# Sixteen weight-block magnitudes: rounded down to powers of two per partition, spread by a bfloat16 product, and taken earlier in VectorE's slot

## The chip, the cores and the metric

The kernel runs on one core of a Trainium2 chip. Its engines are TensorE (PE in the profile), VectorE (DVE), ScalarE (ACT), GpSimd (POOL) and SyncE (SP), which issues the DMAs. The metric is the device time of one execution in microseconds, the median of several runs: before the change 503.26 us over three runs (503.25 to 504.53).

## The reference

A Flamingo block: gated cross-attention and then a gated feed-forward layer with ternary weights and 8-bit activations. What matters for this change is the attention half.

```python
qp = q @ Wq.T                                   # q is the layernorm of x, 8 x 100 x 1024
k, v = jnp.split(latent_kv @ Wkv_expand.T, 2, axis=-1)
attn = softmax(where(causal, qh @ kh.T / sqrt(64), min))      # 16 heads of 64
x = x + tanh(g_xattn) * ((attn @ vh) @ Wout.T)
wq_scale = 1 / clip(mean(abs(w)), 1e-5)         # w1 and w2 of the FFN: round, clip to -1..1
x = x + tanh(g_ffn) * bitlinear(gelu(bitlinear(layernorm(x), w1)), w2)
```

Wq and Wout are 1024 x 1024. The host cuts each into eight blocks of 128 partitions by 1024 elements. They aren't multiplied in float32: each is scaled by a power of two and split into two float16 halves, high and low, and three float16 products replace the float32 one. The power of two comes from the largest magnitude of the block over all 128 partitions.

## The kernel before, in words

There are 16 such blocks, called jobs: job 0 to 7 are blocks of Wq, 8 to 15 (`KC + o`) blocks of Wout. Each goes through five steps.

1. `largest(job)` on VectorE: one reduce over 1024 elements gives each partition's largest magnitude in `wm` (line 786). A multiply of the identity by it (line 787) writes a 128 x 128 diagonal matrix, `peaks`, in `region_d`, and raises `peaks_made`.
2. The "M" unit on TensorE: a product of all ones with that diagonal (line 1189) gives every partition all 128 magnitudes. In float32 one such product shows as two MATMUL records.
3. `scale(job)` on VectorE: a reduce over the 128 columns (line 794) gives the block's maximum on every partition in `wg`. `power_below` raises it to at least a tiny number and cuts it to its exponent bits (lines 798 and 799), and then come the reciprocal (line 805) and the factors in `wi` and `ws`. For Wout blocks one of them is a two-input product with the gate (line 813).
4. `split_hi(job)` on ScalarE writes the high half (line 603).
5. `split_lo(job)` on VectorE writes the low half (line 819). It raises `w_lo`, which the products of TensorE and SP's next load of that buffer wait for.

The order is written out by hand in slots. The attention has 32 groups (`NGROUP`), one per slot s; each engine runs a loop over s with its own list of work per slot, and the engines meet through semaphores. In slot s VectorE does: reciprocal of the sums of group s-1 (line 949), minimum over the scores of group s (line 956, which reads `pair` in even slots and `bank` in odd ones), clips of feed-forward weight tiles to -1..1 (line 887), low half of the attention output (`attn_low`, odd slots, line 941), copies of V (`copy_v`, line 881), `scale` of the job of slot s-1, `largest` of the job of slot s, `split_lo` of the job of slot s-3, sums of weight tiles (line 893). Jobs 2 to 7 have their `largest` in slots 0, 4, 8, 12, 16 and 20, jobs 8 to 15 in slots 9, 11, ..., 23. `copy_v` stands in slots 3, 7, 11, 15, 19, 23 and 27.

TensorE in slot s: scores of groups s and s+1 (even s), the M unit of the job of slot s-1, the products K, Q and V of the next pair of heads (lines 1193, 1169 and 1199), transposes of the probabilities (line 1236), and in even slots the weighing of V (line 1249). ScalarE in slot s: four exponentials (line 663), sign of weight tiles (line 619), copies of K and Q (lines 612 and 614), copy of the transposed probabilities (line 678), high half of the attention output (line 684), `split_hi`. GpSimd in slot s: one multiply per group (line 553), which starts when the reciprocal is there, and from slot 15 on two or three roundings of weight tiles to integers (line 512), each of which frees one of the four stage buffers that SP's loads fill. The loads of Wout blocks stand in SP's list at slots 9, 11, ..., 23.

## Time and profile before

| what | value |
|---|---|
| median of three runs | 503.26 us |
| the profiled execution, its own time | 505.9 us |
| its span, first to last instruction | 504.1 us |
| TensorE matmul busy | 445.6 us (88%), 2950 instructions |
| VectorE busy | 293.4 us (58%), 600 instructions |
| ScalarE busy | 250.6 us (50%) |
| GpSimd busy | 169.3 us (34%) |
| mean granted TensorE clock | 0.965 |
| chain of waits, shares of the span | TensorE 56%, VectorE 17%, DMA 7%, GpSimd 6%, ScalarE 6%, issue 6% |

The busy shares are means over stages that differ. The slotted attention runs from about 52 us to 240 us, then come the output projection, the feed-forward layer and its output. Out of the 40 slices of 12.6 us in the profile, VectorE's busy digits are 8 and 9 in those from about 139 us to 202 us (slices 12 to 16), twice as high as over most of the rest. That stretch holds slots 15 to 25. Slot 16's minimum starts at 143.31 us, slot 20's at 168.28 us, slot 24's at 193.26 us: 25.0 us for four slots, with the same work in each four. In a row of the timeline the duration stands second; an instruction's end is seen some 0.07 us later than the next one on its engine can start, so the spacing of two starts is what one costs.

### The profile page before, as it was taken

The numbers are of one execution on the slowest core, as the hardware profiler recorded it, in microseconds if no ns is written. First come the engines' busy times: TensorE is split into PE (matmuls) and PEld (weight loads), VectorE is DVE, ScalarE is ACT, GpSimd is POOL, SyncE is SP. The second block draws the span as 40 slices with busy tenths as digits, with TensorE's granted clock in tenths as the row PEclk, the third lists the DMA queues.
The fourth block names the chain that finished last, engine by engine and source line by source line (L and its number), as shares of the span: only waits on it lengthen the run. The fifth ranks groups of instructions, "written<-read, shape, count | busy, mean of one in ns | idle before, by whom it ended". The sixth has DMA issues, their size and how long they took to land.

```text
span 504.1 us, 8053 instructions
## 1 busy us (share of the span) xinstructions
PE 445.6 (88%) x2950; PEld 270.8 (54%) x2950; DVE 293.4 (58%) x600; ACT 250.6 (50%) x572; POOL 169.3 (34%) x156
## 2 busy tenths in 40 slices
PE   0578999998979798988999997998996999999997
PEld 0356565766756565755556653444442346565553
DVE  2596785759698888822215712886884774211221
ACT  3454766676758587856287932663673331000000
POOL 1220021201269596911000001679667784000000
PEclk9995999999999999889999997999898899999999
DMA  7950477786169766787398602557967984210011
GB/s 221 293 229 6 161 285 249 294 302 252 42 214 332 284 238 226 250 295 263 87 336 297 201 0 85 166 136 185 244 198 188 220 161 96 79 49 33 35 40 46
DMA packets 51752, 92.19 MB, mean 183 GB/s; under 512 B 29664, under 2 KB 31712, under 8 KB 51584
## 3 DMA queue, kind: packets, MB, share of 16 engines
q1 hardware_dynamic: 51712, 91.67, 57.4%
q8 instruction: 24, 0.39, 0.3%
q14 instruction: 16, 0.13, 0.1%
HBM read 81.82 MB, written 3.28 MB: 169 GB/s over the span
## 4 chain that ended last, share of the span: by engine, by line
PE 56%; DVE 17%; DMA 7%; POOL 6%; ACT 6%; issue 6%; SPq 1%; ACTq 0%; POOLq 0%; DVEq 0%
PE pair L1169 21%; PE pair L1367 16%; PE pair L1330 5%; PE pair L1199 4%; DMA region_c<-ctx_t 3%; POOL region_i L512 2%; POOL region_i L532 2%; DVE wm L786 2%; PE bank L1249 2%; DVE region_w L819 2%; PE pair L1193 2%; DVE region_w L887 2%; DMA stage<-w 1%; DMA region_h<-region_c 1%; DVE h_part L1050 1%
## 5 line engine op out<-in xcount | busy, mean ns | idle before, releaser
L1330 PE MATMUL pair<-region_w,region_q 128*128 128x512 fp8e4 (+1 forms) x448 | 95.7, 398 | 10.5 <-ACT region_aw L732 6.7
L512 POOL TENSOR_SCALAR region_i<-stage,wtot 128x1024 int16<-128x1024 f32 x64 | 75.5, 1189 | 54.7 <-DVE wtot L912 29.3
L1169 PE MATMUL pair<-region_x,region_w 128*128 128x400 f16 x384 | 71.9, 342 | 6.7 <-ACT region_h L612 4.8
L553 POOL TENSOR_TENSOR region_q<-region_q,srcp 100x400 f32<-100x400 f32 x32 | 38.1, 1190 | 117.6 <-DVE srcp L949 117.6
L1330 PEld LDWEIGHTS pair<-region_w,region_q 128*128 128x128 bf16 (+1 forms) x448 | 40.4, 102 | 60.8 <-issue 10.3
L1169 PE MATMUL pair<-region_aw 128*128 128x400 f16 x384 | 68.4, 338 | 3.2 <-DVE region_aw L941 3.2
L1169 PEld LDWEIGHTS pair<-region_x,region_w 128*128 128x128 f16 x384 | 37.4, 100 | 37.9 <-ACT region_h L612 8.4
L1169 PEld LDWEIGHTS pair<-region_aw 128*128 128x128 f16 x384 | 37.5, 99 | 30.9 <-issue 3.9
L631 ACT ACTIVATE region_i<-stage 128x1024 bf16<-128x1024 f32 x45 | 47.6, 1059 | 4.0 <-DMA stage<-w 2.4
L619 ACT ACTIVATE region_w<-region_i 128x1024 fp8e4<-128x1024 int16 x32 | 33.6, 1061 | 28.3 <-POOL region_i L512 28.2
L1136 DVE TENSOR_TENSOR region_q<-pair,region_q 128x384 f32<-128x384 f32 (+1 forms) x16 | 9.2, 573 | 62.7 <-PE pair L1367 59.0
L1367 PE MATMUL pair<-region_aw,region_w 128*128 128x416 bf16 x256 | 45.2, 339 | 0.0
L1050 DVE TENSOR_REDUCE h_part<-region_aw 128x1 f32<-128x1024 f32 x25 | 30.4, 1214 | 25.3 <-ACT region_aw L732 25.3
L732 ACT ACTIVATE region_aw<-pair,row 128x1024 f32<-128x1024 f32 x25 | 27.7, 1109 | 34.2 <-PE pair L1330 34.2
L1367 PE MATMUL pair<-region_h,region_w 128*128 128x384 bf16 x256 | 42.3, 326 | 0.0
L1193 PE MATMUL pair<-region_c,region_w 128*128 128x400 f32 x64 | 25.8, 551 | 16.2 <-DMA region_c<-ctx_t 16.2
L1367 PEld LDWEIGHTS pair<-region_aw,region_w 128*128 128x128 fp8e4 x256 | 25.0, 98 | 19.9
L1367 PEld LDWEIGHTS pair<-region_h,region_w 128*128 128x128 fp8e4 x256 | 24.8, 98 | 16.2
L532 POOL TENSOR_SCALAR region_i<-region_aw,row 128x1024 int16<-128x1024 f32 x25 | 30.7, 1238 | 5.9 <-DVE row L1059 4.6
L1199 PE MATMUL pair<-region_w,region_c 128*100 128x128 f32 x256 | 29.7, 275 | 0.0
L663 ACT ACTIVATE region_q<-pair,least 100x100 f32<-100x100 f32 x64 | 21.2, 343 | 16.5 <-DVE least L956 16.4
L1199 PEld LDWEIGHTS pair<-region_w,region_c 128*100 128x100 f32 x256 | 28.2, 167 | 0.8
(150 smaller groups left out, 663.7 us busy)
## 6 DMA issues: line engine op xcount, KB each, us to landing
stage<-w SPq DMA_DIRECT2D x120, 512.0 KB, 4.7
region_w<-wq SPq DMA_DIRECT2D x8, 512.0 KB, 4.6
region_w<-wout SPq DMA_DIRECT2D x8, 512.0 KB, 5.7
region_w<-x_tok SPq DMA_DIRECT2D x8, 400.0 KB
region_x<-x_t SPq DMA_DIRECT2D x4, 800.0 KB, 5.8
region_w<-wkv SPq DMA_DIRECT2D x8, 256.0 KB, 4.4
out_t<-region_q SPq DMA_DIRECT2D x8, 208.0 KB, 1.9
out_t<-region_q SPq DMA_DIRECT2D x8, 192.0 KB, 1.9
```

Source lines behind the costliest of these rows:

```text
L512: nc.gpsimd.tensor_scalar(wint[:, int_slot(t), :], stage_tile(n), wtot[:, p // 2, 2:3], 0.0, ALU.mult, ALU.add).then_inc(w_int, 1)
L532: nc.gpsimd.tensor_scalar(hint[:, c % 2], h_rows[:, t % 2, c, :], row[:, 8, t:t + 1], 0.0, ALU.mult, ALU.add).then_inc(h_int, 1)
L553: nc.gpsimd.tensor_tensor(sm[:, g % NSM], sm[:, g % NSM], srcp[:, g % 2, :].to_broadcast([S, HB, S]), ALU.mult).then_inc(normed, 1)
L619: nc.scalar.activation(quantised_tile(t), wint[:, int_slot(t), :].rearrange("p (k m) -> p k m", k=KC), ACT.Sign, saturate=False).then_inc( ...
L631: nc.scalar.activation(wint[:, 0, :].bitcast(BF16), stage_tile(n), ACT.Abs, accum_out=wsum[:, p // 2, i:i + 1]).then_inc(abs_done, 1)
L732: nc.scalar.activation(h_rows[:, t % 2, c, :], pair[i % 2][:, :], ACT.Gelu, scale=row[:, 6, t:t + 1])\
L1050: last = nc.vector.tensor_reduce(h_part[:, t % 2, c:c + 1], h_rows[:, t % 2, c, :], AX.X, ALU.max, apply_absolute_value=True)
L1169: last = nc.tensor.matmul(out, wk[a], xk[b], start=(k == first and n == 0), stop=(k == final and n == 2))
L1193: last = nc.tensor.matmul(bank[u % 3][:, 0:HALF], w[:, k, :], ctx_sb[:, k, t], start=(k == 0), stop=(k == LC - 1))
L1199: last = nc.tensor.matmul(bank[u % 3][0:S, b * P:(b + 1) * P], ctx_sb[:, k, n * S:(n + 1) * S], w[:, LC + k, :], start=(k == 0), stop=(k = ...
L1330: last = nc.tensor.matmul(out[g * REST:g * REST + w, :], x, w1_q[:, j:j + 4, kk, :], start=(kk == 0), stop=(kk == KC - 1))
L1367: last = nc.tensor.matmul(bank[(2 + u) % 4][:, 0:(CUT, WIDE)[half]], w2_q[:, o, kk, :], hq[half][:, kk, :], start=(kk == 0), stop=(kk == F ...
```

## The change

The rounding down to a power of two (`power_below`) moves from `scale` to `largest`. It is applied to each partition's own maximum in `wm` and no longer to the block's maximum in `wg`. The maximum of 128 powers of two is the power of two of the maximum, so the factors are the same. A power of two is exact in bfloat16, so the diagonal is now written in bfloat16 from the bfloat16 identity, and the M unit is a bfloat16 product with new bfloat16 ones. The diagonal has two buffers, taken in turn (`AT[job] % 2`), where it had one. The float32 diagonal and product stay for one other unit, the magnitudes of the context and of V's weights (`v_magnitudes`, `MAX_V`).

In the slot loop of VectorE, `largest` moves from behind `scale` to behind the clips and ahead of `attn_low`, `finish_scale`, `copy_v`, `attn_scale` and `scale`. GpSimd writes one more constant at the start.

```diff
+        peaks_b = region_d[:, 0:P].bitcast(BF16).rearrange("p (r m) -> p r m", r=2)
+        ones_b = sb("ones_b", [P, P], BF16)
...
+            pool.memset(ones_b[:], 1.0).then_inc(pool_own, 1)
             pool.memset(ones[:], 1.0).then_inc(consts_made, 1)
-            pool.wait_ge(pool_own, 4)
+            pool.wait_ge(pool_own, 5)
...
+            def power_below(v):
+                link(nc.vector.tensor_scalar(v, v, TINY, None, ALU.max))
+                link(nc.vector.tensor_scalar(v.bitcast(I32), v.bitcast(I32), EXPONENT, None, ALU.bitwise_and))
+
             def largest(job):
                 raw, _, arrived, value = job_data(job)
                 dve.wait_ge(arrived, value)
-                link(nc.vector.tensor_reduce(wm[:, job:job + 1], raw, AX.X, ALU.max, apply_absolute_value=True))
-                nc.vector.tensor_scalar(peaks[:, 0, :], ident[:], wm[:, job:job + 1], None, ALU.mult)\
-                    .then_inc(peaks_made, 1)
+                v = wm[:, job:job + 1]
+                link(nc.vector.tensor_reduce(v, raw, AX.X, ALU.max, apply_absolute_value=True))
+                power_below(v)
+                nc.vector.tensor_scalar(peaks_b[:, AT[job] % 2], ident_b[:], v, None, ALU.mult).then_inc(peaks_made, 1)
...
             def scale(job):
                 find_peak((job, "M", 0), job, 1)
                 g = wg[:, job:job + 1]
-                power_below(g)
                 link(nc.vector.reciprocal(ws[:, job:job + 1], g))
...
                     if by_dve(t):
                         clip_tile(t)
+                if s in job_slot:
+                    largest(job_slot[s])
                 if s >= 5 and s % 2 == 1:
                     attn_low((s - 5) // 2)
...
                 if s - 1 in job_slot:
                     scale(job_slot[s - 1])
-                if s in job_slot:
-                    largest(job_slot[s])
...
                 elif kind == "M":
                     pe.wait_ge(peaks_made, COPIED[c, kind, half])
-                    count = 2 if c == NJOB else 1
-                    last = nc.tensor.matmul(bank[u % 3][:, 0:count * P], ones[:], region_d[:, 0:count * P],
-                                            start=True, stop=True)
+                    if c == NJOB:
+                        last = nc.tensor.matmul(bank[u % 3][:, 0:2 * P], ones[:], region_d[:, 0:2 * P],
+                                                start=True, stop=True)
+                    else:
+                        last = nc.tensor.matmul(bank[u % 3][:, 0:P], ones_b[:], peaks_b[:, AT[c] % 2], start=True, stop=True)
```

VectorE in slot 15, before, from the minimum to the low half of job 5 (L786 and L787 are `largest`, L941 `attn_low`, L909 to L912 the scale of w1, L881 `copy_v`, L819 `split_lo`):

```order
L956 TENSOR_REDUCE least<-bank 100x4
L941 SCALAR_TENSOR_TENSOR region_aw<-bank,ws,region_aw 128x400
L909 TENSOR_SCALAR wtot<-pair 128x1
L911 RECIPROCAL wtot<-wtot 128x1
L912 TENSOR_SCALAR wtot<-wtot 128x1
L881 COPY region_h<-pair 100x512 x2
L786 TENSOR_REDUCE wm<-region_w 128x1
L787 TENSOR_SCALAR region_d<-ident,wm 128x128
L819 SCALAR_TENSOR_TENSOR region_w<-region_w,ws 128x1024
```

The same place after the change, where the lines are three to eight higher (L794, L787, L788 and L796 are `largest`, L944 `attn_low`, L884 `copy_v`, L822 `split_lo`):

```order
L959 TENSOR_REDUCE least<-bank 100x4
L794 TENSOR_REDUCE wm<-region_w 128x1
L787 TENSOR_SCALAR wm<-wm 128x1
L788 TENSOR_SCALAR wm<-wm 128x1
L796 TENSOR_SCALAR region_d<-ident_b,wm 128x128
L944 SCALAR_TENSOR_TENSOR region_aw<-bank,ws,region_aw 128x400
L912 TENSOR_SCALAR wtot<-pair 128x1
L914 RECIPROCAL wtot<-wtot 128x1
L915 TENSOR_SCALAR wtot<-wtot 128x1
L884 COPY region_h<-pair 100x512 x2
L822 SCALAR_TENSOR_TENSOR region_w<-region_w,ws 128x1024
```

`largest` has gone ahead of the attention's low half and of both copies of V, and has two more instructions. In slots 19 and 23 it is the same, without the scale of w1 and with a clip behind the minimum.

VectorE in slot 17 before, from the clip to the next slot's reciprocal (L794 to L814 are `scale` of job 6):

```order
L887 TENSOR_SCALAR region_w<-region_i 128x1024
L941 SCALAR_TENSOR_TENSOR region_aw<-bank,ws,region_aw 128x400
L794 TENSOR_REDUCE wg<-pair 128x1
L798 TENSOR_SCALAR wg<-wg 128x1
L799 TENSOR_SCALAR wg<-wg 128x1
L805 RECIPROCAL ws<-wg 128x1
L807 TENSOR_SCALAR wi<-wg 128x1
L814 TENSOR_SCALAR ws<-ws 128x1
L786 TENSOR_REDUCE wm<-region_w 128x1
L787 TENSOR_SCALAR region_d<-ident,wm 128x128
L949 RECIPROCAL srcp<-ssum 100x4
```

The same place after:

```order
L890 TENSOR_SCALAR region_w<-region_i 128x1024
L794 TENSOR_REDUCE wm<-region_w 128x1
L787 TENSOR_SCALAR wm<-wm 128x1
L788 TENSOR_SCALAR wm<-wm 128x1
L796 TENSOR_SCALAR region_d<-ident_b,wm 128x128
L944 SCALAR_TENSOR_TENSOR region_aw<-bank,ws,region_aw 128x400
L802 TENSOR_REDUCE wg<-pair 128x1
L808 RECIPROCAL ws<-wg 128x1
L810 TENSOR_SCALAR wi<-wg 128x1
L817 TENSOR_SCALAR ws<-ws 128x1
L952 RECIPROCAL srcp<-ssum 100x4
```

The block's reduce and its diagonal have gone ahead of the low half and of the previous job's scale, which has lost two instructions. On TensorE the M units keep their places; what they read has changed.

## Rows read from the trace of the kernel before

**Rows 1.** Chain of waits in order of time, slots 15 to 26 (start us, us, what).
```profile
139.97 0.69 DVE region_h L881
...
142.02 1.28 DVE region_w L819
...
149.39 1.28 DVE region_aw L819
...
154.54 1.37 DVE region_d L787
156.04 0.46 PE pair L1189 x2
...
201.31 0.34 PE pair L1220
```

**Rows 2.** VectorE's timeline, slot 19 (start, us, engine, line, out<-in, [idle before <-releaser]).
```profile
160.58 1.06 DVE L887 TENSOR_SCALAR region_w<-region_i 128x1024 fp8e4<-128x1024 int16 x1
162.36 0.63 DVE L941 SCALAR_TENSOR_TENSOR region_aw<-bank,ws,region_aw 128x400 f16<-128x400 f32 x1 [0.72 <-ACT region_aw L684]
...
164.94 0.69 DVE L881 COPY region_h<-pair 100x512 f32<-100x512 f32 x1 [1.06 <-PE pair L1199]
165.55 1.21 DVE L786 TENSOR_REDUCE wm<-region_w 128x1 f32<-128x1024 f32 x1
166.80 0.29 DVE L787 TENSOR_SCALAR region_d<-ident,wm 128x128 f32<-128x128 f32 x1
167.00 1.28 DVE L819 SCALAR_TENSOR_TENSOR region_w<-region_w,ws 128x1024 f16<-128x1024 f32 x1
```

**Rows 3.** Groups by line, 0 to 240 us (busy us, mean ns | idle before).
```profile
L798 DVE TENSOR_SCALAR wg<-wg 128x1 f32<-128x1 f32 x17 | 2.6, 154 | 0.6
```

**Rows 4.** GpSimd's timeline: four runs of roundings, and slot 25.
```profile
138.65 3.31 POOL L512 TENSOR_SCALAR region_i<-stage,wtot 128x1024 int16<-128x1024 f32 x3 [3.61 <-DVE wtot L912]
...
145.74 2.21 POOL L512 TENSOR_SCALAR region_i<-stage,wtot 128x1024 int16<-128x1024 f32 x2
...
152.51 3.31 POOL L512 TENSOR_SCALAR region_i<-stage,wtot 128x1024 int16<-128x1024 f32 x3
...
162.33 3.31 POOL L512 TENSOR_SCALAR region_i<-stage,wtot 128x1024 int16<-128x1024 f32 x3
...
204.29 0.85 POOL L553 TENSOR_TENSOR region_q<-region_q,srcp 100x400 f32<-100x400 f32 x1
205.13 2.65 POOL L512 TENSOR_SCALAR region_i<-stage,wtot 128x1024 int16<-128x1024 f32 x2
```

**Rows 5.** VectorE's timeline: instructions that took long beside GpSimd's.
```profile
146.11 1.85 DVE L813 TENSOR_TENSOR wi<-wi,gt 128x1 f32<-128x1 f32 x1
...
154.54 1.36 DVE L787 TENSOR_SCALAR region_d<-ident,wm 128x128 f32<-128x128 f32 x1
...
203.38 2.32 DVE L887 TENSOR_SCALAR region_w<-region_i 128x1024 fp8e4<-128x1024 int16 x1
205.61 3.23 DVE L819 SCALAR_TENSOR_TENSOR region_aw<-region_w,ws,region_aw 128x1024 f16<-128x1024 f32 x1
```

**Rows 6.** TensorE's timeline: M units of slots 2, 13 and 18.
```profile
62.58 0.67 PE L1189 MATMUL pair<-region_d,ones 128*128 128x256 f32 x2 [0.96 <-DVE region_d L829]
...
125.35 0.49 PE L1189 MATMUL pair<-region_d,ones 128*128 128x128 f32 x2
125.67 0.33 PE L1169 MATMUL pair<-region_x,region_w 128*128 128x400 f16 x1
...
156.04 0.46 PE L1189 MATMUL pair<-region_d,ones 128*128 128x128 f32 x2 [0.85 <-DVE region_d L787]
```

**Rows 7.** Chain of waits, later: eight bfloat16 transposes of 128 columns.
```profile
284.51 0.45 PE bank L1307 x8
```

**Rows 8.** Loads of Wout, window 96.2 to 96.5 us: the one issued at 96.31.
```profile
DMA to landing us min/median/max: 6.0/6.0/6.0
```

**Rows 9.** VectorE's timeline, slot 9.
```profile
102.19 0.63 DVE L941 SCALAR_TENSOR_TENSOR region_aw<-bank,ws,region_aw 128x400 f16<-128x400 f32 x1 [2.26 <-ACT region_aw L684]
```

3 lines of the change are left out of this document (removed).

## The prediction

> **What bounds the kernel now.** I read the chain of waits first, then the timelines of VectorE, GpSimd and TensorE where the chain leaves TensorE. The chain is 56% TensorE and 17% VectorE (the table of the page). From the second copy of V in slot 15 (139.97) to TensorE's M unit of slot 18 (156.04) it runs on VectorE alone; the M unit goes as soon as line 787 has built the diagonal. Then it is TensorE to the copy of V at 164.94 [rows 2], and the four slots repeat [rows 1]. After slot 25's exponentials TensorE leads again, from 201.31 on, so whatever slots 15 to 25 give or take should reach the end of the kernel nearly whole.
>
> Three things are to be seen inside that stretch. VectorE still idles 0.72 us before the low half and 1.06 us before the second copy of V in slot 19, and only behind the last copy comes `largest`, which costs 1.45 us from start to start (165.55 to 167.00) and holds up `split_lo` [rows 2]. Second, some instructions take a lot longer than their work. Line 813 writes one element per partition and takes 1.85 us at 146.11; it ends at 147.96, just where GpSimd's run of two roundings ends (145.74 + 2.21 = 147.95). Line 787 takes 1.36 instead of 0.29 us at 154.54 and ends 0.08 us behind GpSimd's run of three (152.51 + 3.31 = 155.82) [rows 2, 4, 5]. These wait for GpSimd. Third, TensorE waits 0.85 us for the diagonal in slot 18 [rows 6].
>
> **How such a wait is measured out.** GpSimd's roundings are spaced 1.10 us (3.31 for three). Line 813 came 0.37 us into the first of two and waited for both; line 787 came at 154.54, before the second of three ended (154.72), and waited for the third as well. In slot 25 a clip came at 203.38, during a rounding; it let the multiply at 204.29 pass too and was done at 205.70, while GpSimd's next instruction had started at 205.13 and stretched. The longest wait, line 819 at 205.61, is 3.23 against 1.28 us, 1.95 us over [rows 2, 4, 5]. All of them fit one rule: VectorE waits for the instruction that GpSimd is in and the one behind it, if that one can go, and no further. I use this rule.
>
> The Trainium skill ("SBUF — State Buffer", Who interferes with whom) has an exclusive lock on the port pair that the two engines share: whichever instruction issues first has it for its whole length, and the other blocks. It also says that a one-source instruction in a two-port mode takes part, and "VectorE: DVE Perf Modes" (The perf-mode tier table) puts a bfloat16 tensor_scalar in the 4x mode, so the new build would block like the old. Taken literally the lock would free VectorE at the end of the instruction in progress; rows 5 show it waiting past that end. That reading is the first rival below.
>
> **Fixed prices.** A linked one-element instruction costs 0.154 us busy [rows 3] and some 0.19 from start to start with its link, so the pair of `power_below` is 0.38: `largest` gains it, `scale` loses it. The bfloat16 build isn't in the trace. The float32 one costs 0.20 to the next start (166.80 to 167.00) [rows 2]; the new one reads and writes half the bytes. Bounds: no change, or down to a one-element instruction's 0.15 [rows 3]; I take 0.16, as its per-partition scalar stays. So `largest` goes from 1.45 to about 1.78. The float32 M unit takes 0.32 us of TensorE (125.35 to 125.67) [rows 6]. For the bfloat16 one the nearest rows are eight bfloat16 transposes of 128 columns in 0.45, 0.056 each [rows 7]; the other end is that it costs as much as now. I take 0.07, a gain of 0.25 each, and only where TensorE leads. The extra constant on GpSimd lies before anything waits for GpSimd.
>
> **Before slot 15.** In slot 2 TensorE idles 0.96 us for the diagonals of the V magnitudes [rows 6], which stand behind job 2's `scale`. That `scale` starts 0.25 earlier (its product) and is 0.38 shorter: -0.6, below the 0.96 that is idle. In slot 9 `largest` is now ahead of the low half, and its block is issued at 96.31 and lands 6.0 later [rows 8], at 102.3; the low half itself started at 102.19 [rows 9]. Both waits end together: +0.1, and the range is 0 to +0.5 with the landing. In slot 11 VectorE has no idle time, so the longer `largest` delays slot 12's minimum, from which the chain goes to exponentials and TensorE: +0.35. In slots 13 and 14 TensorE leads and has two M units: -0.5. Sum -0.65.
>
> **Slots 15 to 25.** In slot 15 `largest` fits into idle time, but `split_lo` then comes at 140.58 while GpSimd is in its second of three roundings and waits for the run to end at 141.96 (138.65 + 3.31); it stood at 142.02 [rows 1, 4]. Gain 0.05. Slot 16: line 813 came at 146.11 behind 1.13 of `scale` (from start to start 0.31 for the reduce, three of 0.19, 0.25 for line 811, each the linked cost of such an instruction), so the clips were through at 144.98. The reduce and the two small instructions take 1.62, the build asks at 146.6 and waits for GpSimd's run to end at 147.95, exactly as line 813 did. But the 1.62 of `largest` now lies inside that wait, and line 813, which comes after, finds GpSimd idle. `scale` is 0.89 (0.31, 0.19, 0.25, two of 0.07), so `split_lo` starts at 148.8 and not at 149.39 [rows 1]: -0.6. Slot 17: before, low half (0.55), `scale` (1.02) and reduce (1.24) led from the clip to the build at 154.54, so the clip was through at 151.73. Now the build asks at 151.73 + 1.62 = 153.35 in the first of three roundings and waits for two of them, to 154.72; low half 0.55 and `scale` 0.64 bring the next slot to 155.94 against 155.82: +0.12. Slot 18: `scale` is 0.38 shorter, but line 813 then asks as GpSimd's rounding begins and waits to the same moment: 0. Slot 19: the clip ends at 161.64, the build asks at 163.26 during the first of three roundings (162.33 on) and goes at 164.54; build and low half take it to 165.1, the two copies to 166.3. Behind them `split_lo` is next: 166.3 against 167.00, -0.7. Four slots give -1.15. Slots 20 to 23 have the same rows: -1.15 again. Slot 24 has no `largest`, its `scale` is 0.38 shorter and line 813 asks just as a run of two begins: between 0 and -1.1, I take -0.5. Sum -2.85.
>
> TensorE can follow. Its own waits in four slots, the 0.85 of rows 6 among them, exceed 1.15; its M units have their diagonal 1.5 us or more earlier, and those waits go. What is late next is VectorE's minimum in even slots. Low halves and copies of V come later in slots 17 and 19; the weighing of V that needs them and the K product that reuses the bank stand in the following slot, behind its scores.
>
> Total -0.65 - 2.85 = -3.5 us. Against the profiled execution's own 505.9 that is 502.4; it stands 2.64 over the median, so I carry the difference: 503.26 - 3.5 = 499.8.
>
> **The rivals.** *The build waits short or not at all.* This is the literal lock, or a bfloat16 build that doesn't meet GpSimd. In slot 17 the build goes at 153.63 or sooner and not 154.72, up to 1.2 off; in slot 19 both copies end by 165.55, then `split_lo` waits for GpSimd's run to end at 165.64, 0.65 off. That and slot 16's 0.1 make -3.1 per four slots: -0.65 - 6.2 - 0.5 = -7.3, about 496. For it: 0.1 us of work has little to wait for. Against: line 813 is smaller still and waited for two.
>
> *The gain is eaten next door.* The -0.6 of slot 2 is lost where weight-tile loads pace slots 9 to 11, and in slots 19 and 23 the copies of V, now up to 0.8 later, hold the K product's bank and give the 0.7 back. Left are slots 16 and 20 (-1.2) and 17 and 21 (+0.24): -0.95, about 502.3. For it: the low half and copies do move behind a wait. Against: TensorE has scores and an M unit between.
>
> *The build waits for GpSimd's whole run.* One mechanism at slots 17, 19, 21 and 23: the build, asking early in a run of three, waits to its end, 155.82 and 165.64, where the old one came late in it or after it. Slot 17 becomes +1.2, slot 19 +0.45, with slot 16's -0.6 some +1.1 per four slots: +2.2 - 0.05 - 0.65 = +1.5, and with slot 2's gain lost +2.1; about 505.0. It decides from builds longer than 2.2 us in these slots. For it: no row shows VectorE let in between two of three roundings. Against: the clip at 203.38 got in while GpSimd's queue went on [rows 4, 5].
>
> **How the numbers follow.** A difference of 0.3%, 1.5 us, is about what a measurement of this kernel can tell. My forecast, around 499.8 and within 498.3 to 501.7, gets 0.5; short waits, 496, 0.2; the gain eaten, 502.3, 0.2; whole runs, 505.0, 0.1. Faster is the first two, 0.7; no change 0.2; slower 0.1. The range goes from 496.0, the short waits, to 503.3, which takes in the eaten gain and the dear end of slot 9.
>
> **What would show it.** The spacing of minima from slot 16 to 20 and 20 to 24 should fall from 25.0 to about 23.8 us each, and slot 16's should start about 0.7 earlier. Line 813's successor should take 0.16 us in slots 16, 20 and perhaps 24; the new build some 1.4 to 1.5 us in slots 16, 17, 19, 20, 21 and 23, ending with a GpSimd rounding. TensorE should wait for no diagonal in slots 16, 17 and 18. I am wrong if the build shows 0.3 us beside GpSimd (then 496), if it takes over 2.2 us (then slower), or if TensorE's K product waits for copies of V.

## The result: 1.7% slower, and the profile after

| what | before | after |
|---|---|---|
| median | 503.25 us (4 runs) | 510.88 us (4 runs, 509.85 to 512.3) |
| ratio, 95% interval | | 1.0171 (1.0133 to 1.021) |
| profiled execution, own time | 505.9 us | 511.38 us |
| its span | 504.1 us | 509.6 us |
| slot 0's minimum starts | 52.75 | 50.53 |
| slot 15's | 134.03 | 131.57 |
| slot 24's | 193.26 | 198.24 |
| slots 16 to 20, and 20 to 24 | 25.0 and 25.0 | 30.8 and 27.9 |

The forecast was 499.8 us, between 496.0 and 503.3. The kernel became slower, and the result lies outside the range. Here and below a median is over all executions, while a ratio leaves out those more than 1.5% above the fastest of their kernel: two of four in experiment 2, three of twelve in experiment 5 and two of 25 of the kernel before in experiments 1 to 4.

Slots 15 to 23 were to give 2.35 us and slot 24 another 0.5. From slot 15's minimum to slot 24's the kernel takes 66.67 us where it took 59.23, 7.44 more, and slot 24 takes 5.92 as before. Two steps from an odd slot to the even one behind it lose 8.96 us, more than the whole: slot 17 to 18 takes 10.12 us where it took 5.23, slot 21 to 22 takes 9.30 where it took 5.23. The other slots together give 1.5 back.

VectorE's timeline in slot 17 of the changed kernel, from the block's reduce to the next slot's minimum (start, us, engine, line, out<-in, [idle before <-releaser]):

```profile
149.53 1.21 DVE L794 TENSOR_REDUCE wm<-region_w 128x1 f32<-128x1024 f32 x1
150.77 0.15 DVE L787 TENSOR_SCALAR wm<-wm 128x1 f32<-128x1 f32 x1
150.96 0.15 DVE L788 TENSOR_SCALAR wm<-wm 128x1 int32<-128x1 int32 x1
151.15 2.52 DVE L796 TENSOR_SCALAR region_d<-ident_b,wm 128x128 bf16<-128x128 bf16 x1
153.57 0.62 DVE L944 SCALAR_TENSOR_TENSOR region_aw<-bank,ws,region_aw 128x400 f16<-128x400 f32 x1
154.12 0.28 DVE L802 TENSOR_REDUCE wg<-pair 128x1 f32<-128x128 f32 x1
...
158.59 0.57 DVE L959 TENSOR_REDUCE least<-pair 100x4 f32<-100x400 f32 x1 [3.66 <-PE bank L1231]
```

GpSimd's timeline in the same stretch:

```profile
148.63 1.69 POOL L556 TENSOR_TENSOR region_q<-region_q,srcp 100x400 f32<-100x400 f32 x1 [4.60 <-DVE srcp L952]
150.30 3.31 POOL L515 TENSOR_SCALAR region_i<-stage,wtot 128x1024 int16<-128x1024 f32 x3
```

TensorE's timeline there:

```profile
154.45 1.18 PE L1172 MATMUL pair<-region_x,region_w 128*128 128x400 f16 x3 [4.55 <-DVE wg L802]
155.42 0.87 PE L1241 MATMUL bank<-ident,region_q 100*100 100x100 f32 x4
156.09 0.54 PE L1225 MATMUL pair<-mask,ident_b 100*100 100x400 bf16 x1
```

The build asks at 151.15, in the first of GpSimd's three roundings, and is done at 153.67, where the third ends (150.30 + 3.31 = 153.61): 2.52 us for 0.26 us of work (a build that GpSimd doesn't hold up takes 0.26, at 146.12). Then come the low half and the reduce of line 802, at 154.12. TensorE has stood still for 4.55 us by then, and what lets it go is `wg L802`. VectorE then idles 3.66 us for the scores. The kernel before had the reduce 1.8 us sooner, and its products of line 1169 ran through without a break (VectorE's and TensorE's timelines of before):

```profile
152.28 0.28 DVE L794 TENSOR_REDUCE wg<-pair 128x1 f32<-128x128 f32 x1
```

```profile
149.92 3.71 PE L1169 MATMUL pair<-region_x,region_w 128*128 128x400 f16 x21
```

The waits of TensorE name the same pair (waiter <- releaser: us in total, times, longest us). After:

```profile
PE pair L1172 <- DVE wg L802: 10.2, 5, 4.6
PE pair L1195 <- DVE wg L802: 1.3, 1, 1.3
```

Before, the diagonal held TensorE up [rows 6]. No product waited for `wg`, only one weight load, for 0.5 us:

```profile
PE pair L1189 <- DVE region_d L787: 5.1, 7, 0.8
```

So 5.1 us of waits for the diagonal went, as forecast, and 11.5 us of waits for `wg` came.

**What the waiting product wants.** A bank is the piece of TensorE's output memory that one product is written to, and a unit is one such product in TensorE's list. The units go through three banks in turn (`bank[u % 3]`). A unit may write its bank once the unit three places ahead of it has been read. For the second Q product of a pair of heads, in slots 17 and 21, that earlier unit is the M unit of the job of slots 16 and 20, and its reader is the first instruction of `scale`, the reduce over 128 columns. That reduce has two consumers: VectorE's own factors, and the bank. `largest` was put ahead of it, with 1.8 us of its own and 2.3 us of waiting for GpSimd.

**The clock makes it dearer.** The windows view by engine, 150 to 160 us, before and after (length, busy us and count of PE, PEld, DVE, ACT, POOL, then the granted clock, DMA share, GB/s):

```profile
150.00:160.00 10.00, 9.15 (x69) 5.76 (x68) 9.65 (x24) 7.75 (x23) 8.77 (x7) 1.00 0.96 358
```

```profile
150.00:160.00 10.00, 5.55 (x31) 3.57 (x32) 6.13 (x14) 4.24 (x13) 5.57 (x6) 0.67 0.74 271
```

A granted clock of 0.67 means that TensorE ran at 1.2 GHz, the lower of its two levels, for about two thirds of these 10 us. It fell while TensorE stood idle, as the same view shows for 153 to 154 us, with no product running and a clock of 0.66; from 154 to 160 it was 0.50:

```profile
153.00:154.00 1.00, 0.00 (x0) 0.00 (x0) 1.00 (x2) 0.00 (x0) 0.62 (x1) 0.66 1.01 352
```

Behind the gap the mask products of line 1225 take 0.54 us where line 1220 took 0.33. From the released product to slot 18's minimum it is 4.1 us (154.45 to 158.59), where it was about 2.8 before (153.1 to 155.90). Slot 17's minimum itself starts 2.2 us earlier than before, so the release at 154.40 comes 5.9 us behind it, where it came 1.9 us behind it before (152.56 against 150.67). And before, it had slack: 18 of line 1169's 21 matmuls precede the product that needs the bank, so that one stood at about 153.1, some 0.6 us behind the reduce.

### The profile page after: what moved, and what is told of

It is laid out like the page before. It is cut to its first block, busy times and chain, and to the rows that moved or that the text cites. A ratio compares the mean times of both kernels' runs of the same rounds, so it can differ in the third digit from the quotient of the medians.

```text
span 509.6 us, 8022 instructions
## 1 busy us (share of the span) xinstructions
PE 441.7 (87%) x2934; PEld 267.0 (52%) x2934; DVE 298.9 (59%) x600; ACT 250.1 (49%) x572; POOL 166.2 (33%) x157
## 4 chain that ended last, share of the span: by engine, by line
PE 52%; DVE 21%; DMA 8%; issue 6%; ACT 6%; POOL 5%; SPq 1%; ACTq 0%; POOLq 0%; DVEq 0%
PE pair L1172 19%; PE pair L1372 17%; PE pair L1335 6%; PE pair L1204 3%; DVE region_w L890 3%; DMA region_w<-wout 3%; DVE wm L794 2%; DMA region_c<-ctx_t 2%; POOL region_i L515 2%; DVE region_d L796 2%; PE pair L1231 2%; POOL region_i L535 2%; DVE least L959 1%; PE bank L1254 1%; DVE region_aw L822 1%
## 5 line engine op out<-in xcount | busy, mean ns | idle before, releaser
L1335 PE MATMUL pair<-region_w,region_q 128*128 128x512 fp8e4 (+1 forms) x448 | 92.1, 388 | 11.1 <-ACT region_aw L735 7.2
L515 POOL TENSOR_SCALAR region_i<-stage,wtot 128x1024 int16<-128x1024 f32 x64 | 74.4, 1173 | 61.5 <-DVE wtot L915 29.4
L1172 PE MATMUL pair<-region_x,region_w 128*128 128x400 f16 x384 | 74.2, 348 | 17.0 <-DVE wg L802 10.2
L556 POOL TENSOR_TENSOR region_q<-region_q,srcp 100x400 f32<-100x400 f32 x32 | 35.4, 1106 | 118.8 <-DVE srcp L952 118.8
L1372 PEld LDWEIGHTS pair<-region_h,region_w 128*128 128x128 fp8e4 x256 | 24.8, 98 | 16.1
L681 ACT COPY region_q<-bank 100x400 f32<-100x400 f32 x32 | 15.9, 497 | 34.1 <-PE bank L1254 19.4
L1204 PE MATMUL pair<-region_w,region_c 128*100 128x128 f32 x256 | 31.4, 283 | 0.0
L1204 PEld LDWEIGHTS pair<-region_w,region_c 128*100 128x100 f32 x256 | 29.9, 174 | 0.7
```

Source lines behind the costliest of these rows:

```text
L515: nc.gpsimd.tensor_scalar(wint[:, int_slot(t), :], stage_tile(n), wtot[:, p // 2, 2:3], 0.0, ALU.mult, ALU.add).then_inc(w_int, 1)
L556: nc.gpsimd.tensor_tensor(sm[:, g % NSM], sm[:, g % NSM], srcp[:, g % 2, :].to_broadcast([S, HB, S]), ALU.mult).then_inc(normed, 1)
L1172: last = nc.tensor.matmul(out, wk[a], xk[b], start=(k == first and n == 0), stop=(k == final and n == 2))
L1204: last = nc.tensor.matmul(bank[u % 3][0:S, b * P:(b + 1) * P], ctx_sb[:, k, n * S:(n + 1) * S], w[:, LC + k, :], start=(k == 0), stop=(k = ...
L1335: last = nc.tensor.matmul(out[g * REST:g * REST + w, :], x, w1_q[:, j:j + 4, kk, :], start=(kk == 0), stop=(kk == KC - 1))
L1372: last = nc.tensor.matmul(bank[(2 + u) % 4][:, 0:(CUT, WIDE)[half]], w2_q[:, o, kk, :], hq[half][:, kk, :], start=(kk == 0), stop=(kk == F ...
```

## The experiments

All medians stand against runs of the kernel before made in the same set, and ratios carry their 95% interval.

**1. The old place, everything else kept.**

```diff
-                if s in job_slot:
-                    largest(job_slot[s])
                 if s >= 5 and s % 2 == 1:
                     attn_low((s - 5) // 2)
...
                     scale(job_slot[s - 1])
+                if s in job_slot:
+                    largest(job_slot[s])
```

> The change with one part undone: largest stands behind scale again in VectorE's slot, while the early floor to a power of two, the bfloat16 diagonal and the bfloat16 product stay. Theory A (TensorE's Q product waits for the bank of the M unit, whose reduce now stands behind largest and its wait for GpSimd): no wait of TensorE for the reduce of scale in slots 17 and 21, 500 to 503 us, ratio to before 0.994 to 1.000. Theory B (only the build's wait for GpSimd, through later minima and low halves, costs the time): the build comes late in GpSimd's run as before, also 500 to 503 us. Theory C (the contents, two more linked instructions ahead of the product, cost the time): 507 us or more.

Measured: 504.21 us against 503.21, 1.0029 (1.0002 to 1.0057), a little over what A and B forecast and far from C's 507. Four slots take 25.39 and 25.39 us. TensorE waits for no reduce and again for the diagonal:

```profile
PE pair L1195 <- DVE region_d L796: 7.6, 8, 1.1
```

The place is nearly the whole loss, 1.4 of 1.7%. The floor per partition, the bfloat16 diagonal and product gain nothing here, and may cost 0.3%.

**2. The new place alone, on the kernel before** (float32 diagonal in two buffers, the floor left in `scale`).

```diff
+                if s in job_slot:
+                    largest(job_slot[s])
                 if s >= 5 and s % 2 == 1:
...
-                if s in job_slot:
-                    largest(job_slot[s])
```

> The kernel before with only the new place of largest, ahead of attn_low, the copies of V and scale; the diagonal stays float32 (two buffers in turn), the product float32, the floor in scale. Theories A and B: the loss is here whole, 508 to 513 us, ratio 1.010 to 1.020, with builds of 2.5 us in slots 17, 19, 21 and, by A, TensorE waiting 3 us or more for the reduce of scale in slots 17 and 21. Theory C: 502 to 504 us.

Measured: a median of 512.7 us and a ratio of 1.0122 (1.0037 to 1.0207), which rests on two executions, 505.78 and 511.44 us. By the time alone the loss could be a quarter of the changed kernel's or all of it. The profiled execution took 515.09 us, so only the steps between neighbouring slots are read from it. Slot 17 to 18 grows by 4.91 us and slot 21 to 22 by 4.11, the same two steps by nearly the same amounts as in the changed kernel (4.89 and 4.07). VectorE in slot 17, and TensorE's waits:

```profile
154.95 2.92 DVE L787 TENSOR_SCALAR region_d<-ident,wm 128x128 f32<-128x128 f32 x1
```

```profile
PE pair L1169 <- DVE wg L794: 8.9, 3, 4.7
```

A float32 diagonal waits for GpSimd like a bfloat16 one. Experiments 1 and 2 enclose the cause: without the new place 0.3% is left of the loss, and with it alone the two long steps are there as in the changed kernel.

**3. The new place, with `scale`'s reduce ahead of `largest`.** If the bank is what counts, one instruction of 0.28 us moved back should free TensorE, although the build waits as before.

```diff
+                if s - 1 in job_slot:
+                    find_peak((job_slot[s - 1], "M", 0), job_slot[s - 1], 1)
                 if s in job_slot:
                     largest(job_slot[s])
...
                 if s - 1 in job_slot:
-                    scale(job_slot[s - 1])
+                    scale(job_slot[s - 1], True)
```

> The changed kernel with the reduce of scale (the one that reads and releases the M unit's bank) moved ahead of largest; the rest of scale stays behind it, and the builds still wait for GpSimd. Theory A: TensorE's waits of 4.6 us for that reduce go, and with them the loss: 498 to 503 us, ratio 0.990 to 1.000. Theory B: builds of 2.5 us stay, so 507 us or more, ratio over 1.008.

Measured: 504.87 us, 1.0045 (1.0009 to 1.0082). Slot 17 to 18 is back at 6.04 us. In slot 17:

```profile
150.18 0.28 DVE L802 TENSOR_REDUCE wg<-pair 128x1 f32<-128x128 f32 x1
...
152.13 2.18 DVE L796 TENSOR_SCALAR region_d<-ident_b,wm 128x128 bf16<-128x128 bf16 x1
```

```profile
PE pair L1175 <- DVE wg L802: 0.8, 1, 0.8
PE pair L1201 <- DVE region_h L885: 1.6, 2, 0.8
```

The build still waits 2.18 us, and TensorE waits for the reduce no more than 0.8 us. Most of the loss, 6.0 of 7.6 us (510.88 - 504.87, of 510.88 - 503.25; by the ratios 1.26 of 1.71%), hung on the reduce that frees the bank. The time lies between the two forecasts, 1.9 us above A's and 2.1 below B's, so the wait of the build costs something of its own; experiment 5 takes it away. The second line above is a further wait: TensorE's K products of slots 20 and 24 now wait for the copies of V, 0.8 and 0.7 us. That is the wait of the rival "the gain is eaten next door", which the changed kernel doesn't show.

**4. A diagonal that doesn't meet GpSimd, in the new place.** The Trainium skill ("VectorE: DVE Perf Modes", What auto-detection actually checks) lets a one-source instruction use two ports only where the outermost dimensions of source and destination are both even or equal. The diagonal is therefore written as 3 rows of 43 columns with a gap behind each, from a source that is one run of 129.

```diff
-                nc.vector.tensor_scalar(peaks_b[:, AT[job] % 2], ident_b[:], v, None, ALU.mult).then_inc(peaks_made, 1)
+                nc.vector.tensor_scalar(thirds[:, AT[job] % 2, :, 0:43], ident_w[:, 0:P + 1].rearrange("p (a b) -> p a b", a=3),
+                                        v, None, ALU.mult).then_inc(peaks_made, 1)
```

> The changed kernel with the diagonal built as three rows of 43 with a gap behind each, 129 columns, so that the build should not meet GpSimd on its port; the product takes the 129 columns. The order is the changed one. Theory A: builds take 0.3 us beside GpSimd; the reduce of scale is late by largest alone (1.8 us and not 4.3), TensorE's wait in slots 17 and 21 falls below 2 us, 499 to 504 us. Theory B: 498 to 502 us. If the builds still take 2.5 us, the layout does not avoid GpSimd and the run tells nothing of the two.

Measured: 501.79 us, 0.9962 (0.9931 to 0.9992). In slot 17, with GpSimd's three roundings running from 151.58 on:

```profile
152.43 0.28 DVE L798 TENSOR_SCALAR thirds<-ident_b,wm 128x129 bf16<-128x129 bf16 x1
...
155.78 0.57 DVE L962 TENSOR_REDUCE least<-pair 100x4 f32<-100x400 f32 x1 [1.80 <-PE bank L1234]
```

```profile
PE pair L1175 <- DVE wg L805: 4.1, 3, 2.3
```

The build takes 0.28 us beside GpSimd, which agrees with that rule. The `largest` that is left ahead of the reduce, 1.8 us, still makes TensorE wait 2.3 us at worst, and VectorE idles 1.80 us behind it. So the place still costs in that slot: 6.03 us to slot 18's minimum, where the free build at the old place (the first kernel of experiment 6) takes 4.56. Over the whole stretch it doesn't: slots 15 to 24 take 55.8 us here and 57.7 there, as slots 19 and 20 are shorter, and the two medians are level. With a build that waits for nothing, the new place isn't shown to cost time.

**5. Both together** (3 and 4).

> Both causes taken away at once: the reduce of scale ahead of largest, and the diagonal in three rows of 43 that does not wait for GpSimd. If the loss of the changed kernel has two parts, the wait of TensorE for the M unit's bank (theory A) and the builds' 2.5 us beside GpSimd (theory B), this has neither: slots 16 to 20 and 20 to 24 within 23.5 us each, no TensorE wait over 1 us for the reduce, 496 to 500 us, ratio 0.985 to 0.995, below both kernels. If only one of the two mattered, it is level with port_free (501.8 us).

Measured: 501.03 us against 502.44, 0.9936 (0.9904 to 0.9968), twelve executions. All sixteen builds lie between 282 and 284 ns:

```profile
L798 DVE TENSOR_SCALAR thirds<-ident_b,wm x16: 282/283/284, 14.9 to 184.5; 128x129 bf16<-128x129 bf16 x16
```

Four slots take 24.6 and 24.8 us, above the 23.5 of the forecast, and TensorE waits for the reduce once, 1.1 us. Slot 17 to 18 takes 4.15 us, against 6.03 in experiment 4 and 6.04 in experiment 3, so each part shows in that step. The kernel is faster than the kernel before and the changed one. By how much is less clear: 1.4 us by the medians and 3.2 by the ratio (0.0064 of 502.44), since the ratio counts nine executions with a median of 499.43. The times don't part it from experiment 4: the intervals of the ratios overlap.

**6. Is the gain the layout's alone?** The gapped rows on the kernel before, in float32, nothing moved; and the same in experiment 1's kernel.

```diff
-                nc.vector.tensor_scalar(peaks[:, 0, :], ident[:], wm[:, job:job + 1], None, ALU.mult)\
+                nc.vector.tensor_scalar(thirds[:, :, 0:43], ident_w[:, 0:P + 1].rearrange("p (a b) -> p a b", a=3),
+                                        wm[:, job:job + 1], None, ALU.mult)\
```

> The kernel before with one edit: its float32 diagonal is built as three rows of 43 with gaps, so that it does not wait for GpSimd; place, floor and float32 product as before. It parts the port from the bfloat16 product and early floor: if those two give nothing, this is level with old_place_free (ratio 0.993 to 0.998 to before); if they are worth the 0.5 to 1 us that the prediction gave them, it is that much slower than old_place_free, 501.5 to 503 us.

> largest back at its old place behind scale, with the early floor, the bfloat16 product and the diagonal that does not wait for GpSimd. It takes away only the 1.3 us builds of slots 17 and 21. Theory B's share at the old place: 0 to 2.5 us below old_place (504.2 us), so 501.5 to 504. If the new place is worth anything by itself, this is slower than reduce_first_free by 2 us or more.

Measured: 500.45 against 502.68, 0.9963 (0.9927 to 0.9999), and 500.74 against 502.44, 0.9951 (0.9923 to 0.9978). The two are level, and their intervals overlap with those of experiments 4 and 5. The float32 build in gapped rows takes 0.35 us in all sixteen jobs. What can be measured as a gain is the layout that keeps the build clear of GpSimd; the early floor, the bfloat16 product and the new place add nothing to it that these runs could tell.

**7. All of `scale` ahead of `largest`,** with the build that waits and with the free one.

```diff
+                if s - 1 in job_slot:
+                    scale(job_slot[s - 1])
                 if s in job_slot:
                     largest(job_slot[s])
```

> The changed kernel with scale ahead of largest at the new place, the diagonal as in the change. Theory A's part goes (no TensorE wait for the reduce), theory B's stays (builds of 2.2 to 2.5 us in slots 17, 19, 21, 23): 502 to 506 us, like reduce_first (504.9 us).

> As reduce_first_free, but the whole of scale stands ahead of largest, and both ahead of attn_low and the copies of V. The gate product of scale then comes earlier in GpSimd's run. By the two-part theory within 1 us of reduce_first_free; if the gate product now waits for a whole run in slots 18 or 22, up to 2 us slower than it.

Measured: 505.17 us, 1.0046 (1.0014 to 1.0077), and 500.13 us, 0.996 (0.993 to 0.9989). Both equal their partners with the reduce alone in front (3 and 5) within the intervals: it is the reduce that matters, not the factors behind it.

**8. The changed kernel once more,** to see whether the stretch repeats.

> The changed kernel once more beside a kernel of this set, to see that its distance holds: ratio 1.012 to 1.022 to before, with TensorE waiting over 4 us for the reduce of scale in slots 17 and 21.

Measured: 510.4 us against 502.68, 1.0166 (1.0105 to 1.0227). Slot 0 started at 52.21 this time, 1.7 us later than in the first profile, but slot 17 to 18 took 10.11 us and TensorE waited 10.1 us in four waits. The loss is steady; the early start of slot 0 in the first profile isn't.

**What VectorE waits for.** The prediction had a rule: the instruction that GpSimd is in, and one more. The next five kernels append stretches of GpSimd work behind the kernel's last output, with VectorE asking for a 128 x 128 diagonal (or, where said, something smaller) in each. Each is one execution, and only the durations in it are read.

**9. Asking in the third of eight roundings,** with five kinds of work.

```diff
+                for k in range(RUN):
+                    nc.gpsimd.tensor_scalar(probe_to[:, k], stage[:, 0, :], wtot[:, 1, 2:3], 0.0,
+                                            ALU.mult, ALU.add).then_inc(probe_p, 1)
```

> The kernel before with five stretches added behind its last output. In each GpSimd does eight roundings of 128x1024 without a pause, and VectorE asks, when the second is done, for one instruction: the float32 diagonal, the bfloat16 diagonal, a product of two one-element columns, the diagonal in rows of 42 with gaps, and the bfloat16 diagonal again with a wait (long satisfied) ahead of each rounding. The prediction's rule (the instruction in progress and one more): each of the first three goes after the fourth rounding, durations 2.2 us or less. Rule of the whole run: it goes after the eighth, some 6.6 us. Literal lock: after the third, about 1.1 us. Rows with gaps: 0.3 us in all rules if they do not meet GpSimd. Total some 45 to 50 us over the kernel before.

```profile
501.00 1.14 DVE L1161 TENSOR_SCALAR region_d<-ident,wm 128x128 f32<-128x128 f32 x1 [2.42 <-POOL region_h L578]
510.04 1.04 DVE L1169 TENSOR_SCALAR region_d<-ident_b,wm 128x128 bf16<-128x128 bf16 x1 [7.89 <-POOL region_h L578]
519.00 0.99 DVE L1163 TENSOR_TENSOR wi<-wi,gt 128x1 f32<-128x1 f32 x1 [7.92 <-POOL region_h L578]
527.97 0.28 DVE L1165 TENSOR_SCALAR region_d<-ident_b,wm 128x126 bf16<-128x126 bf16 x1 [7.97 <-POOL region_h L578]
```

Float32, bfloat16 and the one-element product all wait about 1 us, for the rounding in progress and no longer (the fifth stretch has 1.04); the gapped rows don't wait. Neither my rule nor the whole run.

**10. The same, asked at seven offsets into the third rounding** (0.06 to 1.07 us).

```diff
+                dve.wait_ge(probe_p, RUN * r + 2)
+                for k in range((0, 1, 2, 3, 4, 5, 4)[r]):
+                    link(nc.vector.tensor_scalar(wm[:, 0:1], wm[:, 0:1], TINY, None, ALU.max))
```

> Seven stretches behind the last output of the kernel before, each with eight roundings on GpSimd without a pause. VectorE asks for the bfloat16 diagonal after the second, behind 0, 1, 2, 3, 4 and 5 linked one-element instructions of 0.19 us, so 0.1 to 1.0 us into the third; the seventh has 4 again and a satisfied wait ahead of each rounding. Theory D (GpSimd's instructions stand in a queue that fills while one runs, and VectorE stands behind those already in it): the number of roundings waited for grows with the offset, 1 at 0.1, 2 at 0.25 to 0.45, 3 or more late in the rounding; durations up to about 2.5 us. Prediction's rule: 2 at every offset, 1.2 to 2.1 us. Whole run: over 5 us everywhere. Theory E (the offset is nothing; only kernels with other work see more than one): the diagonal goes after the rounding in progress at every offset, 0.2 to 1.1 us.

```profile
502.52 1.11 DVE L1162 TENSOR_SCALAR region_d<-ident_b,wm 128x128 bf16<-128x128 bf16 x1 [2.41 <-POOL region_h L578]
...
539.10 0.28 DVE L1162 TENSOR_SCALAR region_d<-ident_b,wm 128x128 bf16<-128x128 bf16 x1
547.28 0.91 DVE L1161 TENSOR_SCALAR wm<-wm 128x1 f32<-128x1 f32 x5 [7.90 <-POOL region_h L578]
548.22 1.19 DVE L1162 TENSOR_SCALAR region_d<-ident_b,wm 128x128 bf16<-128x128 bf16 x1
```

1.11, 0.85, 0.66, 0.47, 0.28, and 1.19 where it was asked 0.03 us before the next rounding began and waited that one out (0.28 again in the seventh). It is never more than one rounding. By the Trainium skill ("SBUF — State Buffer", Who interferes with whom) whoever issues first has the pair for its whole instruction; by that rule, this trace agrees. Experiment 11 doesn't, and there the measurement decides.

**11. The changed kernel's own pattern:** GpSimd opens with its multiply (line 556's shape) and then does six roundings; VectorE comes from clips, a reduce and small instructions, varied over eight stretches.

```diff
+                nc.gpsimd.tensor_tensor(probe_y, probe_y, srcp[:, 0, :].to_broadcast([S, HB, S]), ALU.mult).then_inc(probe_p, 1)
```

> Eight stretches behind the last output of the kernel before. In each GpSimd runs a 100x400 multiply and then six roundings; VectorE runs a minimum, then clips (1, 2, 0, 1, 1, 0, 0, 1), reduces over 1024 (1, 1, 1, 0, 1, 0, 2, 1), one-element instructions (2, 2, 2, 7, 2, 9, 0, 2), and then the bfloat16 diagonal; in the fifth each rounding has satisfied waits, in the eighth the roundings read different buffers. Theory F (a clip that holds up GpSimd's multiply lets its next instructions pile up, and VectorE stands behind the pile): the diagonal waits for two or three roundings, 1.4 to 2.5 us, in the stretches with clips (1, 2, 4, 5, 8) and for the one in progress, 0.2 to 1.1 us, in those without (3, 6, 7). Theory G (a long reduce ahead of the diagonal does it): long in 1, 2, 3, 5, 7, 8 and short in 4 and 6. Theory H (it needs the waits or the change of buffers in GpSimd's instructions): long in 5 or 8 alone.

```profile
L1175 DVE TENSOR_SCALAR region_d<-ident_b,wm x8: 4549/5802/6116, 503.7 to 562.8; 128x128 bf16<-128x128 bf16 x8
```

Every one of the eight builds waits to the end of the run, up to 6.12 us, whatever VectorE did before and whether the roundings had semaphore waits or not. Something in how the run opens, not in what VectorE does, makes the difference to experiment 10.

**12. What opens the run.** VectorE now always asks 2.0 us after the stretch begins. (The stretches stand behind the last output, as in the others, not in slot 13 as the expectation has it.)

```diff
+        KINDS = ["none", "multiply", "gap", "third", "plain", "small", "none", "multiply"]
```

> In slot 13, eight stretches of GpSimd work are added, alone with VectorE, and in each VectorE asks for the bfloat16 diagonal behind a reduce of 1024 elements and four one-element instructions while GpSimd still has instructions to do. The time is longer than the kernel's by the stretches (some 65 us) and says nothing. The stretches differ in how GpSimd's run opens: (1) seven roundings and no multiply; (2) the two-input multiply, whose second operand is broadcast, and six roundings; (3) the same multiply, GpSimd waits for its end, then six roundings; (4) three roundings, the multiply, three roundings; (5) a two-input multiply without a broadcast operand, and six roundings; (6) a one-input instruction of the same 100x400 size, and six roundings; (7) as 1; (8) as 2. Theory J: a run that is opened by a two-input multiply doesn't let VectorE in until it pauses. Then the diagonal takes some 4 to 6 us in 2, 5 and 8, and 1.1 us or less in 1, 3, 6 and 7; in 4 it waits to the end if it is asked behind the multiply. Theory K: the kind of the opening instruction doesn't matter, any build that is asked behind a long reduce waits for the whole run: then all eight are long, 4 us or more. Theory L: only the broadcast operand matters: 5 is short, 2 and 8 are long.

VectorE's builds of the first, second, third, fifth and sixth stretch, and GpSimd's work in the sixth:

```profile
500.91 0.42 DVE L1185 TENSOR_SCALAR region_d<-ident_b,wm 128x128 bf16<-128x128 bf16 x1
...
509.09 5.53 DVE L1185 TENSOR_SCALAR region_d<-ident_b,wm 128x128 bf16<-128x128 bf16 x1
...
516.89 0.25 DVE L1185 TENSOR_SCALAR region_d<-ident_b,wm 128x128 bf16<-128x128 bf16 x1
...
532.64 0.37 DVE L1185 TENSOR_SCALAR region_d<-ident_b,wm 128x128 bf16<-128x128 bf16 x1
...
540.63 5.28 DVE L1185 TENSOR_SCALAR region_d<-ident_b,wm 128x128 bf16<-128x128 bf16 x1
```

```profile
538.68 0.60 POOL L592 TENSOR_SCALAR region_h<-region_h,wtot 100x400 f32<-100x400 f32 x1 [0.38 <-DVE wm L1180]
539.26 6.61 POOL L579 TENSOR_SCALAR region_h<-stage,wtot 128x1024 int16<-128x1024 f32 x6
```

Roundings alone let VectorE in at once (0.42, and 0.32 in the seventh), the multiply ahead of them doesn't (5.53, and 5.53 in the eighth), and a pause of 0.1 us between multiply and roundings lifts it (0.25). In the fourth stretch the build was asked ahead of the multiply and took 0.32. So far that is theory J. But the one-input opener holds VectorE out too (5.28) and the multiply without a broadcast operand does not (0.37): J misses both, K misses the roundings, L misses the one-input opener.

**13. The opener's length and kind.**

```diff
+        KINDS = ["r512", "r768", "r896", "p300", "p400", "s800", "b300", "r512x2"]
```

> Behind the kernel's last output, as in the run on the openers, eight stretches follow in which VectorE asks for the bfloat16 diagonal 2.0 us after the stretch begins, and GpSimd does six roundings behind one opening instruction; only the opener's size varies: (1) a rounding of 512 columns, (2) of 768, (3) of 896, (4) a two-input multiply of 100x300, second operand not broadcast, (5) the same of 100x400, (6) a one-input instruction of 100x800, (7) the multiply with a broadcast operand of 100x300, (8) two roundings of 512 columns and then five whole ones. The time is longer by the stretches and says nothing. Theory M: what counts is only that an opener is shorter than the roundings behind it (1.12 us): then 1 to 4, 7 and 8 wait for the whole run (some 5 us), 6 is short (under 1.1), and 5 (1.03 us before) is at the border. Theory N: the kind counts (a multiply with a broadcast operand or a one-input instruction over 100 partitions hold VectorE out, roundings and a plain multiply do not): then 1, 2, 3, 4, 5 and 8 are short, 6 and 7 long. Theory Q: it is neither and varies from run to run: then 5 and 6 differ from the run before with no rule.

The multiplies of 100x300 and 100x400 without a broadcast operand, and the one-input 100x800:

```profile
525.57 5.50 DVE L1182 TENSOR_SCALAR region_d<-ident_b,wm 128x128 bf16<-128x128 bf16 x1
533.34 0.37 DVE L1182 TENSOR_SCALAR region_d<-ident_b,wm 128x128 bf16<-128x128 bf16 x1
541.32 5.62 DVE L1182 TENSOR_SCALAR region_d<-ident_b,wm 128x128 bf16<-128x128 bf16 x1
```

Short roundings as openers don't hold VectorE out (1.09 for the one in progress, 0.26, 0.25, and 0.56 with two); the broadcast multiply of 100x300 does (5.36). A plain multiply does at 300 columns and doesn't at 400, as in experiment 12. M fails on the roundings and N on the 300 columns; as 5 and 6 repeat the run before, Q fails too. What stands: in four kernels (9, 10, 12, 13) no run of roundings alone kept VectorE out beyond the one in progress, and a float32 instruction over 100 partitions ahead of them kept it out until GpSimd paused, in 14 of the 16 stretches of experiments 11 to 13 where the build was asked behind one with no pause. The two exceptions are the plain multiply of 100x400. Both of these were asked 0.95 us into a rounding, and the one of 100x300 0.06 us into one, so size and moment aren't parted for that kind; for the others the moment doesn't decide, as builds asked 0.85 us (experiment 11) and 1.04 us (100x800) into a rounding were held too. What makes the difference inside the chip stays open.

## Why the prediction was wrong, step by step

**"TensorE can follow" failed, and it carries the loss.** The step listed who waits behind the moved instructions: low halves, copies of V, the K product and its bank. It left out the reduce that opens `scale`, because it counted that reduce only as a link in VectorE's own sum. It is the reader of the M unit's bank, and TensorE's second Q product in slots 17 and 21 waits for it. Experiment 3 moves that one instruction and takes back 6.0 of the 7.6 us. The bank of the K product, which the prediction did look at, wasn't waited for in the changed kernel; it was once the larger wait had gone (experiment 3). The rows for this were there: in the kernel before, the reduce in slot 17 was done at about 152.6 and the product that needs it stood some 0.6 us behind. That slack is less than the 1.8 us of `largest`, with no wait for GpSimd at all, as the 2.3 us of experiment 4 show.

**The rule of the wait failed.** It was drawn from four waits, of which three fitted "whole run" as well (lines 813, 787 and 819). The build was to wait 1.4 to 1.5 us in most slots; the trace has 2.52 at 151.15 and 164.92, 1.42 at 173.65, 2.51 at 179.85 and 192.80. Each ends with GpSimd's run, and each time the multiply of line 556 stands right ahead of the roundings, the pattern of experiment 11. The rival "whole run" had this right, and its test, builds over 2.2 us, was met; but it was priced at +1.5 to +2.1 us without the bank and the clock, where the change costs 7.6. It had a chance of 0.1, far too little, for it was the reading that no row contradicted but the clip at 203.38 [rows 5]. That clip is still unexplained: GpSimd's run had been opened by the multiply there too, and the clip was let in behind a second multiply, some 2.7 us before the run's end. The changed kernel does it again (208.23, 2.43 us).

**The slots, by their own terms.** Slot 15 gave 1.24 us, not 0.05: its run has no multiply ahead, so `split_lo` was let in behind the rounding in progress (138.23, 1.37 us). Slot 16 was to give 0.6. Its gate product ran free as forecast (0.16 us), and the build, forecast to wait for the run's end, ran free too (0.26). But the earlier slot met a new wait: the second clip, asked in GpSimd's multiply, was held through two roundings.

```profile
138.23 1.37 DVE L822 SCALAR_TENSOR_TENSOR region_w<-region_w,ws 128x1024 f16<-128x1024 f32 x1
...
141.06 3.52 DVE L890 TENSOR_SCALAR region_w<-region_i 128x1024 fp8e4<-128x1024 int16 x1
```

So slot 16 took 8.86 us where it took 7.36. Slot 17 was put at +0.12 and measured +4.89. Slot 18 gave 0.95 and was put at 0, as its gate product took 0.16 us. Slot 19 was put at -0.7 and measured +0.35: the build took 2.52 us there, as the rival said, which had +0.45. Slot 20 went as forecast: 0.58 us given, the build 1.42 us, the gate product 0.16; slots 21 to 23 repeat 17 to 19 (+4.07, -0.95, +0.35). Slot 24's 0.5 didn't come. Ahead of slot 15 the sum was to be -0.65 and is -0.24 (2.22 us earlier at slot 0's minimum, 2.46 at slot 15's). The -0.6 of slot 2 came: its minimum gained 0.55 on slot 0's, in experiments 1 and 8 as well. Slots 8 to 11 cost 0.07 and not 0.45; the two M units in slots 13 and 14 gave no 0.5, as those slots took 8.09 us against 7.82.

**What held.** The prices did: 0.38 us for the two small instructions (151.15 - 150.77), 0.16 us from start to start for the free bfloat16 build (146.12 to 146.28), 0.07 us for the bfloat16 M unit from start to start (0.32 before):

```profile
146.62 0.23 PE L1195 MATMUL pair<-region_d,ones_b 128*128 128x128 bf16 x1 [1.28 <-DVE wg L802]
146.69 0.50 PE L1172 MATMUL pair<-region_x,region_w 128*128 128x400 f16 x2
```

The prediction said what would show it wrong, and the second of its three signs, builds over 2.2 us, is what the trace has. It also said that what slots 15 to 25 give or take reaches the end nearly whole: +4.98 us at slot 24, +5.06 at slot 31, +5.5 at the end.

**The sum.** The two profiles differ by 5.5 us, since slot 0 began 2.2 us earlier in this execution of the changed kernel. In experiment 8 it began 0.5 us earlier. By the medians 7.6 us are lost, and the stretch from slot 15 to slot 24 loses 7.4 in one profile and 7.3 in the other: it is nearly the whole loss.

## What to carry to other kernels

Before an instruction is moved behind another, list everything that its completion releases, buffers and banks as well as values, and put the slack of each beside the length of what moves ahead of it; a bank's reader is a consumer like any other. Price a VectorE instruction that meets GpSimd between two bounds, the end of GpSimd's instruction in progress and the end of its whole unbroken run, and not by an average wait. See whether its layout can be changed so that they don't meet; that alone was worth what could be gained here, 0.4 to 0.5%. Behind a stall of some microseconds on TensorE count the slower matmuls too: here 4.1 us for what had taken 2.8.

## What the runs showed of the hardware

- How long VectorE is kept out depends on what opened GpSimd's run: one rounding at most (0.28 to 1.19 us) in a run of roundings, and up to 6.12 us behind the kernel's own multiply. A pause of 0.1 us between multiply and roundings lifted it, in the one stretch that had it. The clips at 203.38 and 208.23 and the plain multiply of 100x400 are exceptions that stay open.
- A 128-column diagonal written as three gapped rows of 43 takes 0.28 us in bfloat16 in all sixteen jobs, beside GpSimd too, in place of up to 2.52.
- After 4.55 us of idle time TensorE's granted clock was 0.67 over 150 to 160 us against 1.00 before. The opposite showed early on, where it was 0.60 in 37 to 45 us before and 0.94 after, and slot 0 began 2.2 us sooner (windows view, before and after). But the kernel with only the gapped float32 diagonal has 0.93 there as well, and the changed kernel began only 0.5 us sooner in its second profile, so this isn't put down to the bfloat16 product:

```profile
37.00:45.00 8.00, 6.03 (x34) 5.78 (x34) 5.60 (x9) 3.87 (x8) 1.54 (x2) 0.60 0.01 3
```

```profile
37.00:45.00 8.00, 4.94 (x40) 3.73 (x41) 5.42 (x15) 4.36 (x9) 0.93 (x1) 0.94 0.00 1
```
